# A gated delta-rule layer with a ternary FFN: the beta and decay projection is issued one tile earlier, its exponentials behind those of the decay matrix

## The edit

The unit `ba` of an even tile goes to the end of the odd tile before it, between the last convolution and the value transposes, on PE and in the order of the banks. DVE's two operations go with it, to just before the o-sum `v_O`. GpSimd's three operations go to the head of the even tile, ahead of the load of x and the gate. ScalarE's Exp and Ln go behind the Exp of E. DVE's beta goes to where `v_ba` was.

```diff
     def unit_order(t):
-               ("conv", t, 0), ("kvk", t + 1, 0), ("qkv", t, 1), ("ba", t, 0)] + [("z", tau, 0) ...] + [
+               ("conv", t, 0), ("kvk", t + 1, 0), ("qkv", t, 1)] + [("z", tau, 0) ...] + [
...
-               ("st", t, 0), ("conv", t, 3), ("kvv", t + 1, 0)]
+               ("st", t, 0), ("conv", t, 3), ("ba", t + 1, 0), ("kvv", t + 1, 0)]
     def pool_slot(e, t):
+        if has_ba(t):
+            g = t // 2 + 1
+            wait_emptied(e, ("ba", t, 0))
+            e.tensor_scalar(out=zn[:], in0=zz[:], scalar1=0.0, scalar2=-2.0, op0=ALU.max, op1=ALU.mult)
+            e.tensor_scalar(out=rl[:], in0=zz[:], scalar1=0.0, scalar2=None, op0=ALU.max).then_inc(s_pz, 1)
+            e.wait_ge(s_pz, g + 1)
+            e.tensor_tensor(out=bX[:, 0:32], in0=zz[:], in1=zn[:], op=ALU.add).then_inc(s_bx, 1)
         if t % 2 == 0 and 0 <= t < NTT - 4:
             pool_xload(e, t // 2 + 2)
         pool_gate(e, t - 1)
...
-        if has_ba(t):
-            (the same five statements, behind rsm)
     def pe_slot(e, t):
         pe_round(e, t, 4, 0)
-        u_ba(e, t)
...
         u_conv(e, t, 3)
+        u_ba(e, t + 1)
         u_kvv(e, t + 1)
         pe_MU(e, t)
     def v_slot(e, t):
         v_round(e, t, 4, 0)
-        v_ba(e, t)
+        v_beta(e, t)
         v_hn(e, t - 1)
...
         v_W(e, t, 0)
-        v_beta(e, t)
         v_cap(e, t, 2)
...
         v_cap(e, t, 5)
+        v_ba(e, t + 1)
         v_O(e, t)
     def s_slot(e, t):
         a_E(e, t + 1, 1)
+        a_ba(e, t)
         a_round(e, t, 2, 1)
...
         a_round(e, t, 5, 1)
-        a_ba(e, t)
         a_conv(e, t, 2)
```

More of the change, by code:

```diff
@@ L320, in unit_order @@
         seq = [("qkv", t, 0), ("E", t + 1, 0), ("E", t + 1, 1)] + [("tot", m, 0) for m in tot_at(t)] + [
-               ("conv", t, 0), ("kvk", t + 1, 0), ("qkv", t, 1), ("ba", t, 0)] + [("z", tau, 0) for tau in z_tiles(t)] + [
+               ("conv", t, 0), ("kvk", t + 1, 0), ("qkv", t, 1)] + [("z", tau, 0) for tau in z_tiles(t)] + [
                ("qkv", t, 2), ("conv", t, 1), ("QK", t + 1, 0), ("QK", t + 1, 1), ("conv", t, 2)] + [
```

## The program it belongs to

```python
mixed = silu(causal_depthwise_conv4(x @ W_qkv.T)); q, k, v = split(mixed)
z = x @ W_z.T
beta = sigmoid(x @ W_b.T)                            # 16 heads
g = -exp(A_log) * softplus(x @ W_a.T + dt_bias)      # 16 heads
def step(S, (q_t, k_t, v_t, g_t, b_t)):              # over 4096 tokens
    S = S * exp(g_t)
    S = S + k_t * (v_t - S.k_t) * b_t                # gated delta rule, 64x64 state per head
    return S, S.q_t
h = rmsnorm(o * silu(z)) * norm_weight
x1 = layernorm(x + h @ W_out.T)
out = layernorm(x1 + ffn(x1))                        # ternary weights, 8-bit activations, 1024 -> 4096 -> 1024
```

## The kernel as it stood

| what | value |
|---|---|
| two timed runs | 2815.93 and 2913.58 us, median 2864.75 us |
| profiled execution | 2838.03 us, span 2836.4 us on its slowest core |
| cores, spans | 2801.4 to 2836.4 us |
| PE busy | 2540.9 us, 90% |
| DVE, ScalarE, GpSimd busy | 62%, 43%, 27% |
| share of PE in the chain that ended last | 81% |
| one odd tile, from 633.0 to 675.4 us | 42.4 us |
| one even tile, from 675.4 to 715.2 us | 39.8 us |
| GpSimd's three operations for `ba` in that tile | 0.33, 1.67 and 0.25 us |

### One profiled run, no edit

How to read it: one execution, slowest core, us unless ns; L and a number is a source line. 1 busy time by engine, 2 the same in 40 slices (tenths; PEclk the granted TensorE clock), 3 DMA queues, 4 the chain that set the end, 5 groups by cost and what they waited for, 6 DMA issues and landing times.

```text
span 2836.4 us, 76751 instructions; the slowest of 8 cores (2801.4 to 2836.4 us)
## 1 busy us (share of the span) xinstructions
PE 2540.9 (90%) x29513; PEld 1464.0 (52%) x29638; DVE 1754.4 (62%) x3058; ACT 1233.7 (43%) x1733; POOL 759.2 (27%) x726
## 2 busy tenths in 40 slices
PE   5888888888888888886549999999999999999998
PEld 3566666666666666664414444444444444444443
DVE  2477777877777788888835455455545545554443
ACT  3666667766666676765312222222222222222121
POOL 3455546555554555555200000000000000000000
PEclk9899999999999999998769999999999999998889
DMA  9344344444434444434632212212221221221211
GB/s 180 113 121 111 98 129 130 121 129 138 120 115 134 128 118 137 131 105 128 203 102 60 60 45 67 64 41 64 64 57 49 67 64 38 67 64 38 64 38 53
DMA packets 270514, 266.19 MB, mean 94 GB/s; under 512 B 210768, under 2 KB 223184, under 8 KB 269520
## 3 DMA queue, kind: packets, MB, share of 16 engines
q1 hardware_dynamic: 266272, 245.47, 30.5%
q0 software_dynamic: 3888, 15.80, 3.4%
HBM read 180.54 MB, written 46.14 MB: 80 GB/s over the span
## 4 chain that ended last, share of the span: by engine, by line
PE 81%; DVE 7%; issue 7%; DMA 2%; ACT 1%; POOL 1%; DVEq 0%; SPq 0%; ACTq 0%; POOLq 0%
PE Fp L1067 16%; PE Fp L1047 16%; PE Fp L1054 16%; PE Gp L736 7%; PE Fp L914 5%; PE Gp L766 4%; PE Gp L879 4%; PE Gp L753 3%; PE Fp L922 2%; PE Gp L808 2%; DVE x1t L1247 1%; PE Fp L952 1%; DVE Sb L1204 1%; DVE w8o L1117 1%; PE Fp L941 1%
## 5 line engine op out<-in xcount | busy, mean ns | idle before, releaser
L1625 ACT ACTIVATE sil<-Fp,xsc 128x512 f32<-128x512 f32 x256 | 175.8, 687 | 897.3 <-PE Fp L1047 897.3
L1047 PE MATMUL Fp<-wg,xqfm 128*128 128x512 fp8e4 x2048 | 495.6, 386 | 25.9 <-DMA xqfm<-xq 24.9
L1054 PE MATMUL Fp<-wu,xqfm 128*128 128x512 fp8e4 x2048 | 494.7, 385 | 0.0
L1067 PE MATMUL Fp<-wd,hqfm 128*128 128x512 fp8e4 x2048 | 456.2, 384 | 2.9 <-DMA hqfm<-hq 2.9
L1364 DVE SCALAR_TENSOR_TENSOR h<-Fp,xsc,sil 128x512 f32<-128x512 f32 x256 | 192.0, 750 | 329.0 <-PE Fp L1054 326.5
L717 POOL TENSOR_TENSOR lnv<-lnv,mhalf 128x1 f32<-128x1 f32 x32 | 17.5, 548 | 1370.0 <-DVE lnv L1404 1370.0
L1047 PEld LDWEIGHTS Fp<-wg,xqfm 128*128 128x128 bf16 x2048 | 202.9, 99 | 276.6 <-issue 61.3
L1067 PEld LDWEIGHTS Fp<-wd,hqfm 128*128 128x128 bf16 x2048 | 202.4, 99 | 251.7 <-issue 32.9
L1054 PEld LDWEIGHTS Fp<-wu,xqfm 128*128 128x128 bf16 x2048 | 202.9, 99 | 250.0 <-issue 33.7
L736 PE MATMUL Gp<-xfm,wqkvT 128*128 128x256 bf16 x2048 | 248.8, 275 | 39.3 <-ACT qkvs L1477 25.7
L736 PEld LDWEIGHTS Gp<-xfm,wqkvT 128*128 128x128 bf16 x2048 | 192.2, 98 | 68.8 <-issue 42.4
(11 more groups left out here) (176 smaller groups left out, 4005.5 us busy)
## 6 DMA issues: line engine op xcount, KB each, us to landing
wblk<-w SPq DMA_DIRECT2D x192, 512.0 KB, 4.7
x1t<-x SPq DMA_DIRECT2D x32, 512.0 KB, 5.9
x1s<-x1t SPq DMA_DIRECT2D x32, 512.0 KB, 3.0
x1g<-x1s SPq DMA_DIRECT2D x32, 512.0 KB, 3.6
out<-ot SPq DMA_DIRECT2D x32, 512.0 KB, 2.6
w8s<-w8o SPq DMA_DIRECT2D x96, 128.0 KB, 3.8
xfm<-xT POOLq DMA_DIRECT2D x15, 512.0 KB, 6.9
wg<-w8s SPq DMA_DIRECT2D x8, 512.0 KB, 7.9
```

The costliest lines, as they stand in the source:

```text
L1047: r = e.matmul(psg, lhsT=xqfm[:, xb + ic * 128: xb + (ic + 1) * 128], rhs=wg8[:, ic * INNER + cc * 512: ic * INNER + (cc + 1) * 512], star ...
L1054: r = e.matmul(psu, lhsT=xqfm[:, xb + ic * 128: xb + (ic + 1) * 128], rhs=wu8[:, ic * INNER + cc * 512: ic * INNER + (cc + 1) * 512], star ...
L1067: r = e.matmul(psolA if oc == 0 else psolB, lhsT=hqfm[:, kk * 128:(kk + 1) * 128], rhs=wd8[:, kk * 1024 + oc * 512: kk * 1024 + (oc + 1) * ...
L1625: e.activation(out=sil[:, (cc % 2) * 512:(cc % 2) * 512 + 512], in_=psg, func=AF.Silu, scale=xsc[:, 4 + 2 * (t % 2):5 + 2 * (t % 2)]).then ...
```

## Measured

The edit cost 0.51% of the run time.

| | before | changed |
|---|---|---|
| median | 2817.89 us (42 runs) | 2831.18 us (43 runs) |
| range | 2811.79 to 2913.58 us | 2825.74 to 2891.79 us |
| profiled execution | 2838.03 us | 2833.02 us |
| ratio, changed to before | | 1.0051, 95% interval 1.0036 to 1.0066 |

The change makes the kernel 0.51% slower: 0.0051 x 2817.9 = 14.4 us. The two medians differ by 13.3 us.

A forecast was written before the change was run, and what follows sets the result against it. The prediction took PE to bound the attention stage, with idle time at hand-overs. Its terms, 0.8 + 0.7 - 0.5 = +1.0 us per pair over 16 pairs, put +16 us on the profiled 2838: 2855 us, range 2822 to 2900.

The forecast's parts named there:

- The late bank: End of odd tiles: next tile's first qkv waits for DVE to empty the projection's bank, delaying round 1; +0.8 us average.
- Exp and Ln ahead of PE's copies: Even tiles: ScalarE's exponential and logarithm come right before copies PE needs, about 0.6 us with the drain; +0.5 us.
- GpSimd's three operations at the head: Head of the even tile: GpSimd's 2.2 us push the gate and the rstd later; may cost 0.2 us more.
- The projection taken off PE's full stretch: Projection's 0.50 us on the chain leaves a place where PE is full for one with slack; -0.5 us per pair.
- The two table loads per pair: ScalarE loses two 1.28 us loads; the copy of P behind them ended before PE asked for it, so nothing counted.
- the rival outcome: Late qkv start absorbed by slack further on, 2.57 us of table loads on the path in half the pairs: -20 us, 2818 us.
- The sum and its base: 0.8 + 0.7 - 0.5 = +1.0 us per pair, 16 pairs: +16 us on the profiled 2838 us; predicted 2855 us.

## Looking back

### Why the prediction was right or wrong

**The main cause.** The change loses 14.4 us (ratio 1.0051, interval 1.0036 to 1.0066), nearly all of it in two hand-overs to PE, both in even tiles. By the trace the larger one is a PSUM bank: the small projection now holds the bank that the next tile's first qkv needs, and DVE empties it only behind its weight capping. That qkv used to run while PE waited for the o-sum, now it runs after, and round 1's second half starts 2.18 instead of 1.47 us behind the start of the o-sum (DVE's last operation of a tile). With the bank emptied two capping pieces earlier and nothing else altered, it was back at 1.47 us; the time was then 1.0035 of before (1.0006 to 1.0064), an interval that still holds 1.0051, so this share rests on the trace. The other one is ScalarE's Exp and Ln, which now precede a copy and a silu that PE waits for: 0.53 us. With them and DVE's beta put back, table loads included, the kernel took 1.0012 of before (0.9984 to 1.0040). With both undone and the projection still at its new place it took 0.9991 (0.9965 to 1.0017): no loss is measured any more, and at most 0.17% could be left.

**The late bank: right.** The forecast was that the first qkv waits for DVE's emptying and round 1 for that qkv, at 1.0 us where DVE is late, 0.8 on average. Measured are 0.71 us at round 1, and on top the o-sum itself comes later: from DVE's second state update to the o-sum it takes 675.50 - 672.21 = 3.29 us with the two operations in between, before 673.94 - 670.85 = 3.09 us. They cost 0.20 us there and not the 0.36 us of the forecast, since the second starts 0.10 us behind the first. That makes 0.9 us. The median of the whole odd tile went from 42.24 to 42.49 us, but it was 42.27 us with Exp and Ln alone put back, so it scatters as much as it moved.

**Exp and Ln ahead of PE's copies: right.** Forecast +0.5 us, measured +0.53 us.

**GpSimd's three operations at the head: a term that the trace doesn't bear out.** 0.2 us per pair were forecast, for a later gate and rstd. The operations do shift the gate, which starts 2.76 us behind the o-sum with them at the head and 1.84 us without, but with them put back as well PE's starts moved by at most 0.09 us. The times, 1.0011 against 1.0012 of before with some 0.0026 to either side, can't tell 0 from the 3 us that 0.2 us per pair would make. The scaling that waits for GpSimd's rstd starts 0.92 us later in the kernel with both causes undone than before the change (15.32 against 14.40 us behind the o-sum), and PE doesn't fall behind for it: z and everything up to the fourth qkv come 0.40 to 0.43 us earlier than before.

**The projection taken off PE's full stretch: right in sign, a little less in size.** Forecast -0.5 us, measured -0.43 us (z starts at 12.47 instead of 12.90 us with both causes undone). At its new place, where PE was said to have slack, it moves the matmuls of the odd tile's o-sum from 39.74 to 40.18 us behind the o-sum before, but the o-sum stands behind DVE's other work there and came no later than said above.

**The two table loads per pair: right to count nothing.** 30 loads of 1.283 us went, 38.5 us of ScalarE, and the rival outcome put 20 us of them on the path. With the loads back the kernel took 1.0012 of before instead of 1.0051, and PE needed 25.01 instead of 24.98 us from z to the o-sum's matmuls. Nor was the late qkv absorbed further on, as that outcome wanted: the 0.71 us and 0.53 us are still there, less the 0.43 us saved, when the o-sum's matmuls start (38.69 against 37.86 us).

**The sum and its base: the step that failed.** The terms gave +1.0 us per pair, 16 us over 16 pairs. Measured are 0.9 + 0.53 - 0.43 = 1.0 us, in 15 pairs, and 14.4 us in the time; the term for the bank was 0.1 us too small and that for GpSimd up to 0.2 us too large, so the match of the sums is in part luck. What failed is the base on which the sum was put. It was the profiled execution of 2838 us, and its slowest core had an FFN stage of 1369.8 us at a granted clock of 0.98, while the six cores at 1.00 took 1341.6 to 1343.3 us: 27 us that are not the kernel's. This gave 2855 us where 2831.18 was measured, and, set beside the given median of 2864.75 us (of 2815.93 and 2913.58 us), it reads as a gain of 0.3%, though the sum said a loss and a loss of 0.51% was measured. The slowest of the six other cores spans 2815.3 us; with the 1.6 us between span and time of that execution (2838.03 against 2836.4) and the 16 us it would have been 2833 us. The lower of the two timed runs, 2815.93 us, gives 2832 us.

### What to carry to other kernels

When units take PSUM banks in turn, moving one unit changes whose emptying releases the unit two places on: find that emptying in its engine's own order, not only the moved unit's length. An operation moved on ScalarE to a place where its table is already loaded saves the loads, but it delays what stood next in the queue, so look first at what PE waits for there. And before a small difference is put on a base time, compare a stage that the change doesn't touch across the cores, and take the base from the cores where it is undisturbed.

### What the runs showed of the hardware

- A change of table on ScalarE cost the load and nothing more in a full stream. In an even tile of before (core 4) the copy ahead of it ended at 693.76 + 0.38 = 694.14 us, the load ran from 694.16 to 695.44 us and the Exp began at 695.46 us. Between the slowest cores of the two profiles, 30 loads fewer go with 39.6 us less busy time, 1.32 us each. The Trainium skill, "ScalarE: Activation LUTs", section "What ACT_TABLE_LOAD costs", states about 1283 ns for the load, with which the trace agrees (1283 ns mean), and some 1380 ns of drain besides for every switch, which these traces don't show; by it the change would have freed 2.66 us per load, and the measurement decides.

```profile
693.76 0.38 ACT L1456 ACTIVATE NtL<-Fp 128x256 bf16<-128x256 f32 x1
694.16 1.28 ACT L1535 ACT_TABLE_LOAD   x1
695.46 0.26 ACT L1535 ACTIVATE bE<-bX 128x64 f32<-128x64 f32 x1
```

- The Trainium skill, "ScalarE: Activation LUTs", section "Rules for kernel authors", advises to do all functions of one table set before switching. The trace agrees that this removes loads (63 to 33 for these two lines), and the runs show no gain from it here, where the loads are off the path.
- The granted clock can differ between cores of one die in a single stage: in the profiled execution of before, from 1480 to 2800 us, cores 4 and 5 were at 0.98 where cores 6 and 7 and the other die were at 1.00, and they took 2% longer for the FFN stage (1369.8 and 1370.1 us against 1341.6 to 1343.3 us).
